# Prologue of an attention kernel: order of the key loads and stores, banks of the left-over products, engines of the context norm

## The edit

- `DN`, the number of groups that VectorE normalises, goes from 6 to 2. The other groups are shared: the first two tiles of each on GpSimd, the rest on ScalarE (`Identity` with a scale and a bias, for which VectorE now also makes minus mean times the reciprocal deviation).
- The fills of ones into the key operands are issued on the sync engine's queue, not on ScalarE's.
- The load of key group 0 is issued ahead of the store of group 1.
- The products of the left-over keys go to `MX` banks and not to `AC`; the value projection no longer waits for them, the first blocks of `max_unit` do.
- The left-over scores are copied out by ScalarE, and their maximum is taken on VectorE behind the 52 blocks of head 0.
- The third part of q is made on VectorE, not GpSimd. The residual of the key split has its own buffer `k_rest`, and no longer waits for q's.
- GpSimd clears `v_head` at its start and not after key groups 6 and 7.

```diff
@@ -65,7 +65,9 @@
     LAG = 3
     MLAG = 4
     EARLY = 4
-    DN = 6
+    DN = 2
+    DS = 4
+    DG = 2
     ONES = 640
     TE = EARLY * GT
     KNR = 4
@@ -145,6 +147,7 @@
         q_t = space1[:, NT * L + KNR * MB:NT * L + KNR * MB + T]
         base = [space1[:, i * FC * T:(i + 1) * FC * T].rearrange("p (c m t) -> p c m t", c=FC, m=2)
                 for i in range(2)]
+        k_rest = space1[:, 2 * FC * T:2 * FC * T + 2 * MB].rearrange("p (i n) -> p i n", i=2)
         la_slot = space1[:, 2 * FC * T:2 * FC * T + 4 * T].rearrange("p (s m t) -> p s m t", s=SLOTS, m=2)
 
         space2 = sb("space2", [128, 7680])
@@ -278,6 +281,11 @@
             sp.dma_start(vw_sb[L:L + 1, :], v_b.rearrange("(a n) -> a n", a=1)).then_inc(S["w_in"], 16)
             sp.wait_ge(S["ctx_in_s"], 16)
             sp.dma_start(ctx_sb[:, TE:NT, :], cv[:, TE:NT, :]).then_inc(S["ctx_in_s"], 16)
+            sp.wait_ge(S["ones_ready"], 1)
+            for i in range(2):
+                for gg in range(2):
+                    sp.dma_start(k_op[i][KR * gg:KR * gg + QR, :].rearrange("r (b n) -> r b n", n=ONES),
+                                 ones_t[:, :].unsqueeze(1).to_broadcast([QR, NM // ONES, ONES])).then_inc(S["ones_in"], 16)
             q_rows = q_parts[:, 0:6 * DH, :].rearrange("h (d j b) t -> h d j b t", j=3, b=2)
             for i, part in enumerate(("q_hi", "q_mid")):
                 sp.wait_ge(S[part], 1)
@@ -320,7 +328,6 @@
             sp.wait_ge(S["q_stored"], 7 * 16)
             sp.wait_ge(S["rows_ready"], 1)
             load_q(q_max[0], 0, qm_loaded)
-            store_k(1)
 
             for gi in range(NB):
                 n0, w = group(gi)
@@ -328,6 +335,8 @@
                 if gi >= 2:
                     sp.wait_ge(kg_loaded[gi % 2], 64 * (gi // 2))
                 load_k(0, 0, n0, w, kg_loaded[gi % 2])
+                if gi == 0:
+                    store_k(1)
                 if gi + 2 < NB:
                     store_k(gi + 2)
                 if gi == 4:
@@ -463,51 +472,50 @@
                 pool.sem_inc(y_stored[i], 64)
 
 
+            def ctx_norm(gi):
+
+                pool.wait_ge(S["cstat_ready"], 1 + (gi >= DS))
+                for j in range(gi * GT, min(gi * GT + DG, NT)):
+                    ins = g.tensor_scalar(ctx_sb[:, j, :], ctx_sb[:, j, :], stat[:, 0, j:j + 1],
+                                          stat[:, 3, j:j + 1], ALU.subtract, ALU.mult)
+                ins.then_inc(S["cn_pool_ready"], 1)
+
+            for i in range(2):
+                step(g.memset(v_head[i][:, :, :], 0.0))
+                step(g.memset(v_head[i][:, :, DH:DH + 1], 1.0))
+
+            ctx_norm(2)
             pool.wait_ge(S["lt_ready"], 1)
             g.tensor_copy(knl_rep[:, :, :],
                           knl_t[:, :].unsqueeze(1).to_broadcast([L + 1, H, NL])).then_inc(S["lrep_ready"], 1)
 
-            pool.wait_ge(S["q_mid"], 1)
-            g.tensor_tensor(q_split[:, 2, :], split_r[:, :, :].rearrange("p i n -> p (i n)"),
-                            q_split[:, 1, :], ALU.subtract).then_inc(S["q_lo"], 1)
-
             def v_copy(par, h):
                 g.tensor_copy(v_head[par][:, :, 0:DH], v_all[:, :, bass.ds(h * DH, DH)]).then_inc(vh_ready, 1)
 
             def left_max_copy(par, h):
                 g.tensor_copy(blockmax[par][:, :, NB:NB + 1], left_max[:, :, bass.ds(h, 1)]).then_inc(lm_ready, 1)
 
-            def ctx_norm(gi):
-
-                if gi == DN:
-                    pool.wait_ge(S["cstat_ready"], 2)
-                for j in range(gi * GT, min(gi * GT + GT, NT)):
-                    ins = g.tensor_scalar(ctx_sb[:, j, :], ctx_sb[:, j, :], stat[:, 0, j:j + 1],
-                                          stat[:, 3, j:j + 1], ALU.subtract, ALU.mult)
-                ins.then_inc(S["cn_pool_ready"], 1)
-
+            ctx_norm(3)
             for gi in range(NB):
                 n0, w = group(gi)
                 c, o = gi // 2, (gi % 2) * MB
                 pool.wait_ge(S["k_hi"], gi + 1)
                 pool.wait_ge(S["k_copied"], gi + 1)
-                g.tensor_tensor(split_r[:, gi % 2, 0:w], split_r[:, gi % 2, 0:w],
+                g.tensor_tensor(k_rest[:, gi % 2, 0:w], k_rest[:, gi % 2, 0:w],
                                 k_split[c % 2][:, 0, o:o + w], ALU.subtract).then_inc(S["k_res"], 1)
-                if DN <= gi + 3 < NB:
+                pool.wait_ge(S["k_mid"], gi + 1)
+                g.tensor_tensor(k_split[c % 2][:, 2, o:o + w], k_rest[:, gi % 2, 0:w],
+                                k_split[c % 2][:, 1, o:o + w], ALU.subtract).then_inc(S["k_lo"], 1)
+                if gi == DS - 2:
+                    ctx_norm(DS)
+                if DS - 2 <= gi < NB - 3:
                     ctx_norm(gi + 3)
-                pool.wait_ge(S["k_mid"], gi + 1)
-                g.tensor_tensor(k_split[c % 2][:, 2, o:o + w], split_r[:, gi % 2, 0:w],
-                                k_split[c % 2][:, 1, o:o + w], ALU.subtract).then_inc(S["k_lo"], 1)
-                if gi in (6, 7):
-                    step(g.memset(v_head[gi - 6][:, :, :], 0.0))
-                    step(g.memset(v_head[gi - 6][:, :, DH:DH + 1], 1.0))
-                if gi == 5:
-                    pool.wait_ge(S["ls_ready"], 1)
-                    left_max_copy(0, 0)
-                    left_max_copy(1, 1)
 
             pool.wait_ge(S["v_ready"], NB)
             v_copy(0, 0)
+            pool.wait_ge(S["ls_ready"], 1)
+            left_max_copy(0, 0)
+            left_max_copy(1, 1)
 
             def max_parts(par, h, more):
 
@@ -567,11 +575,6 @@
             for i in range(6):
                 load_vector(i)
             act.dma_start(ctx_left[:, :], ctx_in[0, NM:NK, :]).then_inc(S["ctxl_in"], 16)
-            act.wait_ge(S["ones_ready"], 1)
-            for i in range(2):
-                for gg in range(2):
-                    act.dma_start(k_op[i][KR * gg:KR * gg + QR, :].rearrange("r (b n) -> r b n", n=ONES),
-                                  ones_t[:, :].unsqueeze(1).to_broadcast([QR, NM // ONES, ONES])).then_inc(S["ones_in"], 16)
             act.wait_ge(S["bn_done"], 1)
             s.activation(rx[:, 0, :], mvx[:, :, 1], ACT.Sqrt).then_inc(S["sd_done"], 1)
 
@@ -596,14 +599,25 @@
                              bias=cols[0:L, TLB:TLB + 1], scale=cols[0:L, TLG:TLG + 1]).then_inc(S["kn_ready"], 1)
 
 
+            def ctx_norm(gi):
+
+                act.wait_ge(S["cstat_ready"], 1 + (gi >= DS))
+                if gi * GT + DG >= NT:
+                    return
+                for j in range(gi * GT + DG, min(gi * GT + GT, NT)):
+                    ins = s.activation(ctx_sb[:, j, :], ctx_sb[:, j, :], ACT.Identity, bias=stat[:, 1, j:j + 1],
+                                       scale=stat[:, 3, j:j + 1])
+                ins.then_inc(S["cn_act_ready"], 1)
+
+            kn_evac(0)
             act.wait_ge(S["q_ready"], 1)
             s.activation(q_split[:, 0, :], q_t, ACT.Copy).then_inc(S["q_hi"], 1)
-            kn_evac(0)
             act.wait_ge(S["lt_ps"], 1)
             s.activation(knl_t[0:L, :], AC[0:L, 0:NL], ACT.Identity, bias=cols[0:L, TLB:TLB + 1],
                          scale=cols[0:L, TLG:TLG + 1]).then_inc(S["lt_ready"], 1)
             act.wait_ge(S["q_res"], 1)
             s.activation(q_split[:, 1, :], split_r[:, :, :].rearrange("p i n -> p (i n)"), ACT.Copy).then_inc(S["q_mid"], 1)
+            ctx_norm(2)
 
             def k_first(gi):
                 n0, w = group(gi)
@@ -613,16 +627,15 @@
                     act.wait_ge(kg_stored[gi % 2], 16 * (gi // 2 - 1))
                 s.activation(k_split[c % 2][:, 0, o:o + w], SCB[:, 1 + gi % 2, 0:w], ACT.Copy).then_inc(S["k_hi"], 1)
 
-                act.wait_ge(S["q_lo"], 1)
                 if gi >= 2:
                     act.wait_ge(S["k_lo"], gi - 1)
-                s.activation(split_r[:, gi % 2, 0:w], SCB[:, 1 + gi % 2, 0:w], ACT.Copy).then_inc(S["k_copied"], 1)
+                s.activation(k_rest[:, gi % 2, 0:w], SCB[:, 1 + gi % 2, 0:w], ACT.Copy).then_inc(S["k_copied"], 1)
 
             def k_second(gi):
                 n0, w = group(gi)
                 c, o = gi // 2, (gi % 2) * MB
                 act.wait_ge(S["k_res"], gi + 1)
-                s.activation(k_split[c % 2][:, 1, o:o + w], split_r[:, gi % 2, 0:w], ACT.Copy).then_inc(S["k_mid"], 1)
+                s.activation(k_split[c % 2][:, 1, o:o + w], k_rest[:, gi % 2, 0:w], ACT.Copy).then_inc(S["k_mid"], 1)
 
             def v_evac(gi):
                 n0, w = group(gi)
@@ -635,14 +648,22 @@
                     k_first(st - 1)
                 if st < NB:
                     kn_evac(st)
-                if st == 2:
-
-                    act.wait_ge(S["cvar_done"], 2)
-                    s.activation(stat[:, 2, TE:NT], stat[:, 1, TE:NT], ACT.Sqrt).then_inc(S["csd_done"], 1)
                 if 0 <= st - LAG - 1 < NB:
                     v_evac(st - LAG - 1)
                 if st <= NB:
                     k_second(st - 1)
```

(54 more changed lines are left out.)

## The program it belongs to

```python
xn  = layernorm(layernorm(x)) * ln_g + ln_b       # 1024 x 128
xfn = layernorm(ctx) * tln_g + tln_b              # 6404 x 96
q, k, v = xn @ q_w + q_b, xfn @ k_w + k_b, xfn @ v_w + v_b
att = einsum("bthd,bnhd->btnh", q, k) / sqrt(8)   # 16 heads
y   = einsum("btnh,bnhd->bthd", softmax(att, axis=2), v)
x   = x + y
x   = x + moe_ffn(layernorm(x))                   # 8 experts, best 2, low-rank parts
```

## The kernel as it stood

| what | us |
|---|---|
| time, median of 3 runs (lowest, highest) | 1153.78 (1153.72, 1156.53) |
| the profiled execution: its own time / its span | 1154.65 / 1152.9 |
| busy in the span: TensorE / VectorE / ScalarE / GpSimd | 1081.5 / 1004.1 / 948.9 / 100.6 |
| VectorE's block reductions, whole kernel | 913.6 in 832, 1.179 in the mean |
| busy from 60 to 70 us: TensorE / VectorE / ScalarE / GpSimd | 8.18 / 9.68 / 6.23 / 9.86 |
| first exponential's table load on ScalarE | at 122.46 |

### Its profile

One profiled execution on the slowest core, in us unless ns is written; L12 is line 12 of the kernel. 1 busy time (PEld: TensorE's weight loads), 2 busy tenths in 40 slices (PEclk: granted clock), 3 DMA queues, 4 the chain that ended last, 5 costly groups with the idle time before them and its releaser, 6 DMA issues.

```text
span 1152.9 us, 25261 instructions
## 1 busy us (share of the span) xinstructions
PE 1081.5 (94%) x10328; PEld 380.4 (33%) x10328; DVE 1004.1 (87%) x1096; ACT 948.9 (82%) x1750; POOL 100.6 (9%) x175
## 2 busy tenths in 40 slices
PE   3886899999999999999999999999999999998997
PEld 1442232323232323232323232323232323345455
DVE  6889999999999999999999999999999997004453
ACT  2551699999999999999999999999999999975510
POOL 4691000000000000000000000000000000000131
PEclk8786799999999999999999999999999999997999
DMA  5223005010101010101010101010101010100000
GB/s 178 97 95 102 17 17 101 25 46 17 46 18 46 17 46 17 46 18 46 18 46 18 46 18 46 18 46 18 46 18 46 18 34 2 42 1 1 1 1 19
DMA packets 42707, 43.19 MB, mean 37 GB/s; under 512 B 23051, under 2 KB 35077, under 8 KB 42463
## 3 DMA queue, kind: packets, MB, share of 16 engines
q1 hardware_dynamic: 41287, 41.10, 13.5%
q10 hardware_dynamic: 1304, 0.48, 0.3%
HBM read 32.70 MB, written 8.45 MB: 36 GB/s over the span
## 4 chain that ended last, share of the span: by engine, by line
DVE 69%; PE 22%; POOL 3%; issue 3%; ACT 2%; ACTq 1%; SPq 0%; DMA 0%; POOLq 0%; DVEq 0%
DVE space L860 66%; PE AC L1190 6%; PE PS L1177 4%; PE PS L1353 2%; PE PS L1112 2%; ACT probs L674 2%; PE PS L1309 1%; POOL space L485 1%; PE PS L1365 1%; PE PS L1375 1%; POOL space L494 1%; DVE space L793 1%; POOL space L499 1%; ACTq L573 1%; DVE bn L799 0%
## 5 line engine op out<-in xcount | busy, mean ns | idle before, releaser
L860 DVE TENSOR_REDUCE space<-PS 128x2 f32<-128x984 f32 (+1 forms) x832 | 913.6, 1179 | 12.5 <-PE PS L1112 12.4
L674 ACT ACTIVATE probs<-PS 128x512 f32<-128x512 f32 x1600 | 864.1, 597 | 48.8 <-PE PS L1177 37.8
L1190 PE MATMUL AC<-probs,v_head 128*32 128x256 f32 x6400 | 507.5, 391 | 0.1
L1112 PE MATMUL PS<-k_op,q_max 64*128 64x492 bf16 (+1 forms) x1664 | 321.5, 380 | 27.9 <-DVE space L860 24.3
L1177 PE MATMUL PS<-q_exp,k_op 64*128 64x512 bf16 x1600 | 323.7, 388 | 9.8 <-ACT probs L674 9.7
L1190 PEld LDWEIGHTS AC<-probs,v_head 128*32 128x32 f32 x6400 | 127.7, 108 | 247.1 <-issue 135.9
L1177 PEld LDWEIGHTS PS<-q_exp,k_op 64*128 64x128 bf16 x1600 | 81.7, 93 | 340.9 <-ACT probs L674 327.2
L1112 PEld LDWEIGHTS PS<-k_op,q_max 64*128 64x128 bf16 x1664 | 95.3, 109 | 90.3 <-DVE space L860 57.3
L516 POOL TENSOR_TENSOR mparts_all<-negmax,zero 128x8 bf16<-128x8 f32 x16 | 3.2, 200 | 635.2 <-DVE negmax L869 635.2
L738 ACT ACTIVATE k_op<-k_op 128x512 f32<-128x512 f32 x16 | 10.1, 630 | 41.0 <-DVE k_op L1013 41.0
L1013 DVE TENSOR_TENSOR k_op<-PS,space 128x1024 f32<-128x1024 f32 x16 | 19.5, 1223 | 26.4 <-PE PS L1353 26.4
(11 more groups left out here) (177 smaller groups left out, 395.9 us busy)
## 6 DMA issues: line engine op xcount, KB each, us to landing
k_op<-k_parts SPq DMA_DIRECT2D x30, 312.0 KB
k_op<-k_parts SPq DMA_DIRECT2D x30, 192.0 KB
k_parts<-space SPq DMA_DIRECT2D x12, 384.0 KB, 2.9
k_op<-k_parts SPq DMA_DIRECT2D x30, 96.0 KB
q_parts<-space SPq DMA_DIRECT2D x7, 256.0 KB, 3.2
q_max<-q_parts SPq DMA_DIRECT2D x32, 56.0 KB
q_exp<-q_parts SPq DMA_DIRECT2D x32, 56.0 KB
space<-in_ctx SPq DMA_DIRECT2D x1, 1632.0 KB, 11.0
```

What stands on the lines that cost most here:

```text
L674: s.activation(probs[:, j % PR, hf * HALF:(hf + 1) * HALF], ST[:, st_bank(h, j, hf), :], ACT.Exp).then_inc(exp_done, 1)
L860: v.tensor_reduce(blockmax_v[par][:, c, kb, :], MU[:, u % 2 * 2:u % 2 * 2 + 2, 0:w], axis=AX.X, op=ALU.max).then_inc(mx_done, 1)
L1112: ins = p.matmul(MU[:, u % 2 * 2 + g, 0:w], q_max[par][rows, :].rearrange("r (p c) -> r c p", c=TA // 2)[:, c, :], k_op[par][rows, n0:n0 + ...
L1190: ins = p.matmul(AC[32 * q:32 * q + VW, c0:c1], v_head[par][:, j, :], probs[:, j % PR, hf * HALF + c0:hf * HALF + c1], start=(k == 0 and p ...
```

## On the chip

New time over old: 0.9918, so faster.

The changed kernel took 1145.48 us (median of 4 runs, 1143.91 to 1146.5) beside 1154.49 us for the kernel before in the same job: a ratio of 0.9918, 95% interval 0.99 to 0.9936. The profiled execution spans 1143.3 us where the one of before spans 1152.9.

The account below looks back on a forecast made before the run. The prediction took VectorE's reductions up to the first maximum, in the prologue, to set the end. Its terms, 1.9 + 5.5 + 3 - 0.7 = 9.7 us saved, gave 1144 us, with a range of 1139 to 1150 us.

Parts of the forecast that it names:

- Everything behind that point moves one for one.: Prologue: whatever follows the first maximum, final at 112.2 us before the change, shifts by as much as that maximum does.
- The fills of ones free about 1.9 us: Start of the kernel: issuing these fills on another queue than ScalarE's takes about 1.9 us off the chain.
- 5.5 us on the way to the first reduction: Before the first reduction at 46.6 us: VectorE loses norms and a copy, gains small operations; 5.5 us counted as saved.
- The first key load no longer waits behind the second store.: Before the first reduction: the load is free of that store; counted within the 5.5 us, with no size of its own.
- GpSimd binds the stages; I count 3 us.: Prologue stages, GpSimd full from 60 us: VectorE waits in gaps of 1.39 and 1.13 us; 3 us counted as regained.
- With two tiles it no longer binds: Prologue stages: GpSimd, given two tiles instead of four taking 2.67 us each stage, stops holding up VectorE.
- 0.7 us for the left-over maxima: Behind the 52 blocks of head 0: the reduction of these maxima now stands there and costs 0.7 us.
- The way to the other side: Prologue stages: TensorE at lower clock takes some 6 us for each of thirteen, not 4.4; time ends near 1158 us.

## Looking back

### Why the prediction came out right, and which steps did not

The prediction was 1144 us; measured were 1145.48. The sum was right (9.7 us forecast, 9.76 us at the first maximum, 9.6 us in the span), but by luck: its two large terms, the way to the first block reduction (7.4 us forecast, 3.56 measured) and the stages that GpSimd held up (3 and 6.8), missed by 3.8 us each, in opposite directions.

**The main cause.** The first maximum of head 0 is final at 102.45 us instead of 112.21, and the kernel behind it is unchanged. It gains 3.56 us because the first block reduction starts earlier, and 6.20 us because GpSimd no longer holds up the key chain on which VectorE's reductions wait. With all four tiles of a group on GpSimd in the changed kernel, its stage took 5.69 us where VectorE's four blocks take 4.38, and the kernel took 1154.64 us: the whole gain was gone, with waits in every stage at full clock. In the kernel before, the chain of waits ran over GpSimd and the keys that it delivers from 44.6 to 82.3 us. The last 1.56 us of VectorE's 6.68 us of waits there came behind 95 us, from value projections at the lower clock, which the changed kernel has all but finished when its clock falls at 94 us.

**"Everything behind that point moves one for one."** Right: the first exponential moved by 9.76 us, the end by 9.6.

**"The fills of ones free about 1.9 us"**, from a ScalarE queue that issued them ahead of its first square root. Right where it was read, gone just behind. The normalisation of x starts its small steps at 10.58 us instead of 12.37 (1.8 us), but its eight operations took 4.17 us instead of 2.14, because the change also moved GpSimd's clears of `v_head` beside them. With the clears moved behind the last key group the eight took 2.14 us and the first reduction came at 40.72 us instead of 43.05. I had read the new place of the clears in the diff and costed them as free, as GpSimd was idle there.

**"5.5 us on the way to the first reduction"**, mostly for norms taken off VectorE. With the fills this made 7.4 us; 3.56 came. This is the step that failed, for three reasons that the runs show. The clears cost 2.0 to 2.3 us of it (first reduction at 40.72 and 40.99 us with them elsewhere). Moving norms off VectorE ended the second statistics (those of the 34 later context tiles) at 36.36 us instead of 37.15 only, as besides the clears two of its small operations stood beside GpSimd's subtractions and took 1.15 and 1.02 us instead of 0.22 and 0.18. And TensorE's own products, at the lower clock and without a gap from 31.6 to 42.5 us, led to the first block. What did move it was the part that I gave half a sentence: their order. The left-over scores no longer stand behind the left-over values, and start at 34.3 us instead of 37.55. With the left-over products alone put back into the accumulator, with their old order of waits, the first reduction came at 45.68 us and the kernel took 1148.32 us.

**"The first key load no longer waits behind the second store."** The order is as said and worth nothing: with the store put back ahead, the first reduction stayed at 43.14 us and the time was 1145.91 us.

**"GpSimd binds the stages; I count 3 us."** The mechanism was right, the size was 6.8 us (6.20 between the marks, and the 0.59 us of the left-over maxima that had to be earned as well), and I named the smaller half of it. I counted the tiles; the clears of `v_head` behind groups 6 and 7 seem to weigh more. Put back there, with two tiles a stage, they cost 3.66 us between the marks against the changed kernel, and 2.9 against the one with the clears at the end. Four tiles, placed so that they cover ScalarE's rounding, made a stage of 4.90 us; the first maximum came 5.30 us later than in the changed kernel, but only 0.69 us of VectorE's waits were from 69 to 80 us, and the rest stood mostly where TensorE had its lower clock. In the kernel before, both came together: stages of 6.64 us twice, behind a row of 4.9. How the 6.2 us split between tiles, clears and clock isn't settled, as the parts do not add up to it singly. "With two tiles it no longer binds" is too strong: its stage is 4.37 us, beside 4.38 for four reductions, and it can't be shorter while it waits for ScalarE's rounding.

**"0.7 us for the left-over maxima"**, whose reduction now stands ahead of the first maximum: 0.59 us.

**The way to the other side**, a TensorE at its lower clock in these stages, didn't come: the granted clock was 1.00 from 50 to 90 us. I had read the full clock of the kernel before from 50 to 60 us only; from 70 to 80 us it had 0.66 there, and from 90 to 100 us 0.70. In the changed kernel it was low ahead of the first block (0.50 from 30 to 40 us).

### What to carry to other kernels

Read a helper engine's stage as a length in time, with its own waits, and compare it with the stage of the bounding engine: 4.37, 4.90 and 5.69 us on GpSimd beside 4.38 on VectorE went with 59.4, 63.8 and 69.9 us from the first reduction to the first maximum. The last two differ only in whether the norms fill a wait or follow it; of what both have over the first, more than 2 us are waits at the start, at TensorE's lower clock. A rare extra piece of work (a clear of 1.6 us in two stages) can cost as much as a steady surplus where the stage has no reserve to win it back: 4.36 us beside 4.38 is none.

An operation moved to an idle engine is free only if it doesn't run beside one that it slows: look up what the other engines do in that stretch (here the clears ran beside operations of VectorE, which took 4.17 us instead of 2.14). And after moving work off an engine, ask which chain is next; here TensorE's and VectorE's chains to the first block ended within a few tenths of each other, so neither alone had much to give.

### What the runs showed of the hardware that I had not expected

A clear on GpSimd, which only writes, slowed fp32 `tensor_scalar` operations of VectorE from on-chip memory to on-chip memory. The eight that normalise x overlap and are 0.34 to 0.35 us long each when undisturbed, 2.14 us together; beside the two clears (1.43 and 1.44 us) four of them took 1.34 to 1.57 us. The Trainium skill, "SBUF — State Buffer", section "Who interferes with whom", says that VectorE and GpSimd share a pair of ports, that `tensor_scalar` can enter a mode that needs this pair too, and that whoever comes second "fully blocks"; the 4.17 us beside the 2.14 us agree with it.

The same happens with small operations. In VectorE's timeline of the changed kernel a sum over 34 columns, which took 0.22 us before, and a scaling, which took 0.18:

```profile
32.97 1.15 DVE L804 TENSOR_TENSOR stat<-bn 128x34 f32<-128x34 f32 x1
...
35.11 1.02 DVE L809 TENSOR_SCALAR stat<-stat 128x34 f32<-128x34 f32 x1
```

They began 0.08 and 0.20 us after subtractions of GpSimd (32.89 and 34.91 us, 1.15 and 1.19 us long) and ended with them. It is so in the kernel with the clears behind the last key group too, 1.9 us earlier (1.14 us at 31.04 and 1.02 us at 33.17). In the kernel before, GpSimd was idle in that stretch, from 32.7 to 38.0 us.

The granted clock of TensorE was 0.50 from 30 to 40 us in the changed kernel, 1.2 GHz, with TensorE busy for 9.64 of the 10 us, and full from 50 us on. With only the place of the first key load changed, the profile shows it full from 34 to 36 us and low from 38 to 46 us instead. Whether the projection behind the first block ran at 1.2 GHz (2.08 us) or at 2.4 (1.13 us) went with 2 us at the first maximum in these two profiles, and with nothing in the times (1145.91 and 1145.48 us). What decides it in one execution isn't shown.
